# A two-layer transformer kernel: its schedule placed anew, the causal mask as a product, a norm moved into another loop, and VectorE's order within a place

**Profile.** One profiled execution on the slowest core, in us unless ns is written; L12 is line 12 of the kernel. 1 busy time (PEld: TensorE's weight loads), 2 busy tenths in 40 slices (PEclk: granted clock), 3 DMA queues, 4 the chain that ended last, 5 costly groups with the idle time before them and its releaser, 6 DMA issues.

```text
span 1141.3 us, 15875 instructions; the slowest of 8 cores (1132.2 to 1141.3 us)
## 1 busy us (share of the span) xinstructions
PE 1018.0 (89%) x4952; PEld 478.0 (42%) x5050; DVE 509.9 (45%) x958; ACT 398.3 (35%) x661; POOL 47.8 (4%) x68
## 2 busy tenths in 40 slices
PE   3658878698989898989988999999999999899997
PEld 1324444344444444444434444444444444344443
DVE  1365847567584758674543123522334113422122
ACT  2345354563646455544442112221123112221111
POOL 1002000000000000000014000000000000000000
PEclk9888999899999999999999999999999999899999
DMA  8929771642434761525576997520043102410001
GB/s 158 175 38 179 127 155 40 121 121 56 111 84 121 130 157 47 122 83 107 119 181 123 179 165 150 143 74 1 7 110 111 33 1 58 108 56 1 1 28 65
DMA packets 121732, 109.59 MB, mean 96 GB/s; under 512 B 80051, under 2 KB 96436, under 8 KB 121652
## 3 DMA queue, kind: packets, MB, share of 16 engines
q1 hardware_dynamic: 100452, 71.33, 23.9%
q0 software_dynamic: 21200, 37.24, 20.4%
HBM read 97.56 MB, written 25.17 MB: 108 GB/s over the span
## 4 chain that ended last, share of the span: by engine, by line
PE 65%; DVE 11%; DMA 9%; issue 7%; ACT 6%; SPq 1%; DVEq 0%; ACTq 0%; POOL 0%; another core or an unknown queue 0%; POOLq 0%
PE pb L619 26%; PE pb L633 9%; PE pb L538 7%; DMA arena<-arena 4%; PE pb L560 4%; DMA arena<-xT 3%; DVE st L793 3%; PE pb L570 3%; PE pb L545 3%; PE pb L388 2%; PE pb L526 2%; DVE arena L887 2%; PE pb L436 1%; DMA arena<-wkT 1%; PE pb L424 1%
## 5 line engine op out<-in xcount | busy, mean ns | idle before, releaser
L619 PE MATMUL pb<-arena 128*128 128x512 bf16 x1504 | 331.3, 379 | 5.9 <-DVE arena L1026 2.4
L619 PEld LDWEIGHTS pb<-arena 128*128 128x128 bf16 x1536 | 149.8, 98 | 186.8 <-issue 7.2
L1026 DVE SCALAR_TENSOR_TENSOR arena<-pb,arena 128x512 bf16<-128x512 f32 x96 | 66.1, 691 | 247.0 <-PE pb L619 232.1
L633 PE MATMUL pb<-arena 128*128 128x512 bf16 x753 | 168.8, 383 | 8.3 <-DVE arena L954 7.5
L767 ACT ACTIVATE arena<-pb 128x512 bf16<-128x512 f32 x96 | 57.0, 597 | 252.9 <-PE pb L619 252.8
L538 PE MATMUL pb<-arena 128*128 128x512 bf16 x504 | 121.2, 383 | 12.3 <-DMA arena<-arena 8.0
L793 DVE BATCH_NORM_STATS2 st<-arena 128x6 f32<-128x512 f32 x192 | 123.5, 685 | 11.3 <-DVE arena L905 2.1
L988 DVE TENSOR_TENSOR arena<-arena 128x512 f32<-128x512 f32 (+2 forms) x136 | 87.3, 642 | 75.6 <-ACT arena L712 68.6
L633 PEld LDWEIGHTS pb<-arena 128*128 128x128 bf16 x768 | 75.6, 99 | 100.8 <-issue 12.4
L712 ACT ACTIVATE arena<-pb 128x512 bf16<-128x512 f32 (+2 forms) x144 | 78.3, 558 | 57.1 <-PE pb L424 43.9
L538 PEld LDWEIGHTS pb<-arena 128*128 128x128 bf16 x512 | 49.7, 98 | 72.2 <-issue 16.1
(11 more groups left out here) (115 smaller groups left out, 816.3 us busy)
## 6 DMA issues: line engine op xcount, KB each, us to landing
arena<-x SPq DMA_DIRECT2D x32, 512.0 KB
arena<-wgu POOLq DMA_DIRECT2D x23, 512.0 KB, 13.6
x2d<-arena SPq DMA_DIRECT2D x32, 256.0 KB, 2.8
y<-arena SPq DMA_DIRECT2D x16, 512.0 KB, 2.9
arena<-xT POOLq DMA_DIRECT2D x7, 1024.0 KB, 21.9
arena<-wdT POOLq DMA_DIRECT2D x3, 2048.0 KB, 61.2
od<-arena SPq DMA_DIRECT2D x32, 128.0 KB
arena<-od SPq DMA_DIRECT2D x16, 256.0 KB
```

Of the source, the lines that this page charges most:

```text
L619: mm = t.matmul(bank[:], wsb[:, ch, :], x3T[q % 2][:, ch, :], start=(ch == 0), stop=(ch == 7))
L633: mm = t.matmul(bank[:], hs[h][:, 128 * j:128 * (j + 1)], wd_blk[h // 8][:, h % 8, 512 * half:512 * (half + 1)], start=(h == 0), stop=(h = ...
L1026: v.scalar_tensor_tensor(hs[h], pb[2 * (f % 2) + 1][:], INV127, gs[f % 2], OP.mult, OP.mult).then_inc(hs_sb, 1)
```

**Starting point.**

- Time, median of 3 runs: 1143.15 us (1141.26 to 1147.23)
- Profiled execution: its own time: 1142.8 us
- Its span, slowest core (core 4): 1141.3 us (8 cores: 1132.2 to 1141.3)
- TensorE busy (matmul): 1018.0 us, 89%
- VectorE, ScalarE busy: 509.9 us, 398.3 us
- Mean granted TensorE clock of core 4: 0.974

**Task.**

```
x = L0_attn_x                                     # [4, 4096, 1024]
x = layernorm(x + softmax(causal(x Wq (x Wk)^T / sqrt(128))) (x Wv) Wo)
g = top-2 gates from token 0 of x                 # 8 experts of rank 64
x = layernorm(x + (x + sum_e g_e (x A_e^T) B_e^T))
Q, K, V = x W_Q, x W_K, x W_V                     # 1024 wide
O = ((Q K^T) * 0.99^(t-s) for s <= t) V           # retention
x = layernorm(x + O^T reshaped to [T, 1024])
x = layernorm(x + (silu(x wg^T/127) * (x wu^T/127)) wd^T/127)   # hidden 3072
```

**Modification.** The places are laid anew: the first part has R0 = 55 places, with the attention windows, projections, norms, expert products and M products at other places. The causal mask of the diagonal blocks is added to the scores by a product of the identity with a tile of -1e30, where VectorE multiplied the exponentials by a mask. VectorE takes its softmax sum of a place behind the place's other work. The third norm's two pairs of tiles are summed inside the gate products, at the products given by `LN3_H`. The second half of wkT is loaded ahead of the expert gather, the first residual tiles wait for another load of xT, and gathers 4 to 7 stand earlier in GpSimd's queue, two of them now ahead of the w_down loads.

```diff
-R0 = 38
-BEGIN = (0, 4, 10, 16, R0 + 2, R0 + 31, R0 + 66, R0 + 107)
-DONE = (3, 10, 16, 26, R0 + 31, R0 + 66, R0 + 107, R0 + 154)
+R0 = 55
+B_EARLY = (0, 3, 10, 22)
+D_EARLY = (3, 10, 17, 30)
+B_LATE = (-7, 29, 62, 104)
+D_LATE = (26, 62, 102, 152)
+P_EARLY = (1, 2, 3, 7, 8, 9, 16, 17, 19)
+P_LATE = (-13, -12, -10, 15, 17, 19, 50, 52, 54, 90, 92, 95)
...
-WO = (-38, -37, -36, -35, -34, -33, -32, -31)
-LN1 = -28
-MID = -20
-BS = (-18, -17, -16, -15, -11, -10, -9, -8)
-LN2 = (-13, -6)
+WO = (-42, -41, -39, -37, -36, -35, -34, -33)
+LN1 = -32
+MID = -21
+BS = (-20, -19, -18, -17, -13, -12, -11, -10)
+LN2 = (-14, -9)
 LN3 = NP - 19
-WO_0 = (9, 9, 10, 10, 11, 11, 12, 12)
-LN1_0 = (11, 15)
-X1_0 = 18
-GATES = 12
-MID_0 = 24
-BS_0 = (25, 25, 26, 26, 29, 29, 30, 30)
-LN2_0 = (28, 32)
-X2_0 = (35, 36)
-M_AT = tuple(range(19, 35))
+LN3_H = ((4, 18), (8, 17), (8, 17))
+WO_0 = (14, 14, 14, 15, 16, 17, 19, 20)
+LN1_0 = (17, 22)
+X1_0 = 23
+GATES = 22
+MID_0 = 30
+BS_0 = (36, 39, 40, 41, 42, 45, 45, 45)
+LN2_0 = (41, 46)
+X2_0 = (52, 53)
+M_AT = (24, 25, 26, 27, 28, 29, 30, 31, 32, 33, 36, 39, 40, 41, 42, 44)
...
                 q0 = max(0, 128 * (j - 4 * k))
-                t.matmul(pb[n % 2][:, q0:512], KT[:, 128 * j:128 * (j + 1)],
-                         QT[k % 2][:, q0:512], start=True, stop=True).then_inc(sc_mm, 1)
+                diag = j >= 4 * k
+                mm = t.matmul(pb[n % 2][:, q0:512], KT[:, 128 * j:128 * (j + 1)],
+                              QT[k % 2][:, q0:512], start=True, stop=not diag)
+                if diag:
+                    mm = t.matmul(pb[n % 2][:, q0:q0 + 128], ident[:], negm, start=False, stop=True)
+                mm.then_inc(sc_mm, 1)
...
-                if j >= 4 * k:
-                    t.wait_ge(mk_sb, j + 1)
-                else:
-                    t.wait_ge(ex_sb, n + 1)
+                t.wait_ge(ex_sb, n + 1)
...
             for p in range(NP):
-                for k, j in steps_at(p):
-                    ...
-                    v.wait_ge(ex_sb, n + 1)
-                    if j >= 4 * k:
-                        v.tensor_tensor(pr[:, q0:q0 + 128], pr[:, q0:q0 + 128], maskA[:, 0:128],
-                                        OP.mult).then_inc(mk_sb, 1)
-                        v.wait_ge(mk_sb, j + 1)
-                    ...
                 for key in r_groups(p):
                     group(key)
...
                         if p == ln2_at(w, h):
                             neg_bias(nb2[:], mv2[:, :, 0], rs2[:], ln2_rs, 2 * w + h + 1, ln2_nb)
+                for k, j in steps_at(p):
+                    ...
+                    v.wait_ge(ex_sb, n + 1)
+                    if j == 0:
+                        ...
+                        v.tensor_copy(acc[k % 2], pr).then_inc(acc_sb, 1)
+                    else:
+                        v.wait_ge(acc_sb, n)
+                        a = acc[k % 2][:, q0:512]
+                        v.tensor_tensor(a, a, pr[:, q0:512], OP.add).then_inc(acc_sb, 1)
...
                     v.scalar_tensor_tensor(hs[h], pb[2 * (f % 2) + 1][:], INV127, gs[f % 2], OP.mult,
                                            OP.mult).then_inc(hs_sb, 1)
-                    if h == 20 and q < 3:
-                        ln3_sums(q + 1, 0)
-                if q < 3:
-                    ln3_bias(q + 1, 0)
-                    ln3_sums(q + 1, 1)
-                    ln3_bias(q + 1, 1)
+                    for i in range(2):
+                        if q < 3 and h in (LN3_H[q][i], LN3_H[q][i] + 1):
+                            ln3_sum(4 * (q + 1) + 2 * i + h - LN3_H[q][i])
+                        if q < 3 and h == LN3_H[q][i] + 2:
+                            ln3_bias(q + 1, i)
...
             cast(wkT_s[:, :, lo], cols(wkT[:, lo]), ld_wkT[0])
+            cast(wkT_s[:, :, hi], cols(wkT[:, hi]), ld_wkT[1])
             g.wait_ge(idx_sb, 2)
             for dst, src, done in ((a_s, a_n, ld_a), (b_s, b_n, ld_b)):
                 g.indirect_dma_start(out=dst, out_offset=None, in_=src[:, :],
...
-            cast(wkT_s[:, :, hi], cols(wkT[:, hi]), ld_wkT[1])
             cast(wqT_s[:, :, hi], cols(wqT[:, hi]), ld_wqT[1])
...
                         g.wait_ge(x3_st[i], 16)
+                    gather(4)
+                    gather(5)
...
-            gather(4)
-            gather(5)
+            gather(6)
+            gather(7)
             wd_rows = wdT.rearrange("(b c p) f -> b p c f", b=3, c=8)
             g.wait_ge(sp_sb, 56)
             cast(wd_blk[0], wd_rows[0], ld_wd[0])
...
-            s.wait_ge(ld_x[1], 16)
+            s.wait_ge(ld_x[0], 16)
             for j in range(4):
                 s.dma_start(out=x0[j], in_=x[128 * j:128 * (j + 1), :]).then_inc(ld_res0, 16)
```

More of the change, by code:

```diff
@@ L27 @@
 KB = 1024
-R0 = 38
-BEGIN = (0, 4, 10, 16, R0 + 2, R0 + 31, R0 + 66, R0 + 107)
-DONE = (3, 10, 16, 26, R0 + 31, R0 + 66, R0 + 107, R0 + 154)
+R0 = 55
[5 more added lines that the diff above has]
+P_LATE = (-13, -12, -10, 15, 17, 19, 50, 52, 54, 90, 92, 95)
+BEGIN = B_EARLY + tuple(R0 + i for i in B_LATE)
+DONE = D_EARLY + tuple(R0 + i for i in D_LATE)
+PLACED = P_EARLY + tuple(R0 + i for i in P_LATE)
+PROJ = (None,) + tuple(PLACED[3 * i:3 * i + 3] for i in range(7))
 FLUSH = (3, 7)
-PROJ = (None, (1, 2, 3), (7, 8, 9), (13, 14, 15)) + tuple((DONE[w - 1] - 12, DONE[w - 1] - 10, DONE[w - 1] - 8)
-                                                          for w in (5, 6, 7))
-PROJ = PROJ[:4] + ((R0 - 4, R0 - 3, R0 - 2),) + PROJ[4:]
 NP = R0 + 8 * NG
@@ L287, in build_F @@
         acc = (acc, at(o_sb, 2 * KB, F32))
-        oT = (oT[0], oT[1], at(o_sb - 4 * KB, KB), at(o_sb - 2 * KB, KB), oT[0], oT[1], oT[0], oT[1])
+        oT = (oT[0], oT[1], at(o_sb - 4 * KB, KB), at(o_sb - 3 * KB, KB), oT[0], oT[1], oT[0], oT[1])
+        negm = at(o_sb - 2 * KB, 256)
         assert pos[0] == 206 * KB, pos[0]
@@ L356, in build_F @@
                       [sem(f"m_ev{i}") for i in range(2)], m_order())
-        sc_mm, ex_sb, mk_sb, acc_sb, pv_mm, ot_sb = map(
-            sem, ("sc_mm", "ex_sb", "mk_sb", "acc_sb", "pv_mm", "ot_sb"))
+        sc_mm, ex_sb, acc_sb, pv_mm, ot_sb = map(
+            sem, ("sc_mm", "ex_sb", "acc_sb", "pv_mm", "ot_sb"))
         bn1, ln1_mv, ln1_rs, ln1_nb, x1_sb = map(sem, ("bn1", "ln1_mv", "ln1_rs", "ln1_nb", "x1_sb"))
@@ L423, in score @@
                 q0 = max(0, 128 * (j - 4 * k))
-                t.matmul(pb[n % 2][:, q0:512], KT[:, 128 * j:128 * (j + 1)],
-                         QT[k % 2][:, q0:512], start=True, stop=True).then_inc(sc_mm, 1)
+                diag = j >= 4 * k
+                if n == 0:
+                    t.wait_ge(cst_dve, 5)
+                mm = t.matmul(pb[n % 2][:, q0:512], KT[:, 128 * j:128 * (j + 1)],
[3 more added lines that the diff above has]
+                mm.then_inc(sc_mm, 1)
             def pv(k, j):
@@ L441, in rowsum @@
                 if k == 0:
-                    t.wait_ge(cst_dve, 4)
+                    t.wait_ge(cst_dve, 5)
                 m_ring.wait_free(t, ("rs", k))
@@ L767, in act_prog @@
                     s.activation(gs[f % 2], pb[2 * (f % 2)][:], AF.Silu, scale=INV127).then_inc(gs_sb, 1)
-                if q < 3:
-                    ln3_act(s, rstd, q + 1, 0)
-                    ln3_act(s, rstd, q + 1, 1)
+                    for i in range(2):
+                        if q < 3 and h == LN3_H[q][i] + 2:
+                            ln3_act(s, rstd, q + 1, i)
                 for j in range(3):
@@ L919, in neg_bias, with ln3_sum @@
                 v.scalar_tensor_tensor(dst, mean, -1.0, rs, OP.mult, OP.mult).then_inc(done, 1)
[L921 to L939, removed]
+            def ln3_sum(f):
+                q, i = f // 4, f % 2
+                v.wait_ge(o_ld[f % 4], 16 * (q + 1))
+                v.wait_ge(g_ld[f % 4], 16 * (q + 1))
+                if f < 2:
+                    v.wait_ge(x2_sb, 32)
+                elif f % 4 < 2:
+                    v.wait_ge(x3_sb, 4 * q)
+                    if q >= 2:
+                        v.wait_ge(y_st[i], 16 * (2 * q - 2))
+                else:
+                    v.wait_ge(x3_sb, f - 1)
+                v.tensor_tensor(yb[i], o_tile(f), res_tile(f), OP.add).then_inc(y3_sb, 1)
+                v.wait_ge(y3_sb, f + 1)
+                stats(yb[i], st2[:, i, :], bn3)
+                if i:
+                    v.wait_ge(bn3, 2 * f + 2)
+                    v.bn_aggr(mv2[:, 0, :], st2[:, 0, :])
+                    v.bn_aggr(mv2[:, 1, :], st2[:, 1, :]).then_inc(ln3_mv, 1)
             def ln3_bias(q, p):
@@ L968, in dve_prog @@
             v.tensor_scalar(ident[:], yb[1][:, 0:128], 0.0, None, OP.is_equal).then_inc(cst_dve, 1)
+            v.tensor_scalar(negm, yb[1][:, 0:128], 0.0, -1e30, OP.is_lt, OP.mult).then_inc(cst_dve, 1)
             v.tensor_scalar(maskA, yb[1][:, 0:512], 0.0, None, OP.is_ge).then_inc(cst_dve, 1)
-            v.wait_ge(cst_dve, 4)
+            v.wait_ge(cst_dve, 5)
             for p in range(NP):
```

(36 more changed lines are left out.)

**Forecast.** TensorE was taken to bound the kernel, leaving 123 us of idle time to win; -12 - 6 - 5 + 3 - 7.5 + 5 = -22.5 us gave about 1121 us, range 1103 to 1141.

**Effect.** The edit saved 1.4% of the run time.

The changed kernel takes 1128.16 us (median of 4 runs) where the kernel before takes 1142.57. In some executions of any of these kernels part of the cores show a lower granted clock and take longer: the ratios leave out the longest of them (here 1145.49 us), and with w_down ahead of the gathers cores 4 and 5 are left out of the split, while two such executions of four remain in its median and ratio. The ratio is 0.9856, 95% interval 0.9813 to 0.9899, so about 16 us less: a gain clear of the noise, but of 1.4%. The profiled execution took 1127.23 us; its slowest core is core 6, with a span of 1125.7 us and a mean granted clock of 0.973.

A forecast was written before the change was run, and what follows sets the result against it.

The forecast's parts named there:

- the last stage: Last stage: third norms inside the gate products win 7.5 us at the seam; w_down loads perhaps 5 us late.
- The second half of wkT, loaded ahead of the expert gather: Early stage: load no longer waits for the gates; 12 of its 16.0 us won, since the later residual delays norm and gates.
- The wait for x2: Early stage: window 1's x2 comes some places earlier relative to its use; 6 of 9.1 us of waiting won.
- VectorE's new order: Two-layer stage: VectorE empties product banks before its softmax sum; 5 us of TensorE's waits for VectorE won.
- the mask products: Two-layer stage: 32 products that add the mask cost about 3 us on TensorE.
- The third norm inside the gate products: Last stage: third norms summed inside the gate products free VectorE at the seam; 7.5 us won.
- w_down was to land about 5 us late: Last stage: w_down loads follow two waiting gathers, start 25 to 30 us later and land perhaps 5 us late.

**Why the prediction was right in sum, and which terms were off.**

The forecast was 1121 us, 22.5 less than before; measured were 1128.16 us, a ratio of 0.9856 (0.9813 to 0.9899), which is about 16 us less. The direction and the bounding engine were right: on core 7, whose products are all in both traces, the span is 20.9 us shorter, and 15.7 of these are time in which TensorE stands idle. The main cause of the outcome: the stretch from the first Q product to the first gate product takes 31.6 us less, and the first quarter's gate products take 18.4 us more. The first stage, up to the first Q product, takes 4.7 us more, and the second to fourth quarters and the down products 8.3 us less.

That the sum came near is partly luck, since its terms erred in both directions. Ahead of the gate products it had 20 us, 12 of them in the first stage, and 26.9 were won, all behind the first stage; for the last stage it had a gain of 2.5 us, and 10.1 were lost.

- **The second half of wkT, loaded ahead of the expert gather, was to win 12 of the 16 us that it had in the chain.** This step had its mechanism wrong. In the chain of waits of the kernel before, 16.0 us is the time for which that load was under way; TensorE had other products meanwhile and waited for it only 1.7 us on core 4, and 2.0 at most on any core (`L526` makes M):

```profile
PE pb L526 <- DMA arena<-wkT: 1.7, 1, 1.7
```

  So there were no 12 us to win, and the first stage got 4.7 us longer: on core 7 TensorE has 624 products in it instead of 603, 16 of them for the mask, and is busy for 104.3 us instead of 99.0. The load's new place is needed all the same, because of the other new places. With that load put back behind the gather in the otherwise changed kernel TensorE waited 13.1 us for it and the gate products began 11.2 us later; with the new places alone on the kernel before it waited 14.5 us.
- **The wait for x2 was to give 6 us.** It was 8.0 us and has gone. It went with the new places alone, too, and stayed (8.5 us) when only VectorE's order and the mask were changed.
- **VectorE's new order was to give 5 us, and the mask products to cost 3.** The two alone, on the old places, brought the gate products forward by 9.0 us, at a ratio of 0.9871 (0.9835 to 0.9908): nearly the whole net gain of the change. With the new places, taking back the order cost about 3 us between the first Q product and the gate products, though VectorE's sums then waited 77.7 us for exponentials. So such waiting, 68.6 us before the change, was mostly VectorE's own slack. The price of the mask products by themselves was not measured.
- **The stretch from the first Q product to the first gate product, forecast to gain 8 us (6 for x2, 5 for the order, 3 lost to the mask), gained 31.6.** On core 7 TensorE's waits in it sum to 42.2 us before and 20.1 after, and its busy time fell from 426.2 to 416.5 us, at a granted clock of 0.98 before and 1.00 after. With the new places alone the waits sum to 20.3 us, with the order and the mask alone to 38.7. The new places made this gain, and the sum had no term for them beyond the 6 us of x2.
- **The parts of the 26.9 us ahead of the gate products.** New places alone 2.7, order and mask alone 9.0, the wkT load 11.2 (taken back from the changed kernel): together 22.9. Each is a difference of single profiled executions, which vary by some 3 us for the same program. The remaining 4 us have no run; the first residual tiles' load was not tried by itself.
- **The third norm inside the gate products was to free the seam ahead of the down products: 7.5 us.** 8.3 us measured; the down products wait 0.8 us instead of 8.3.
- **w_down was to land about 5 us late.** This term was mis-sized: in its place stand 18.4 us, and they came by another way. The loads were issued 24.6 us into the gate products (forecast: near 20) and landed in time, at 685.5 us at the latest, before the first down product at 696.3. But together with the gate and up weights ahead of them they filled the DMA engines while the third norm's chain needed them: two tile transposes took 25.0 and 24.9 us (median 3.2 over the run), the next tile came late, VectorE waited 16.5 us for it in front of a gate product's multiplication, and TensorE stood for 14.2 us. With one twelfth of w_down loaded instead of all of it, the first quarter took 85.1 us instead of 101.6, and the whole 1111.04 us; so 16.5 of the 18.4 us are the price of the full load, although the first transpose still took 22 us behind the other weights. With the w_down loads issued ahead of the two gathers it got worse (108.4 us): a gather behind them in the queue landed after 73 us. Would w_down have been late if the norm had not held the down products up? An estimate: with the 85.1 us they would have begun at 679.7, and they need the last third of w_down 16 products, or about 3.5 us, later, near 683, so some 2 us before it landed; no run shows it.

The prediction looked at when the moved load would land, and not at what would cross its path: the norm it had counted as a gain was moved into the very stretch in which the load runs. In the kernel before, that norm's transposes began at 708 us, after the load had landed (694.6 us at the latest).

**To carry to other kernels.**

A load that is moved has two prices: when it lands, and what every small transfer in its stretch then takes. Before placing a chain of small dependent transfers (store, transpose, reload, gather) under compute, look at the DMA share of that stretch; at 1.0 a transpose took 25 us instead of 3. An entry in a chain of waits tells how long something was under way, not what its removal wins: read what the bounding engine itself waited for it (16.0 us in the chain here, 1.7 us of TensorE's waiting). And parts of a change need not add up: these places brought 2.7 us alone, and the load order that went with them was worth 11.2 us on top of them.

**What the hardware showed.**

A transposing copy of a 128 by 1024 bf16 tile within SBUF landed after 3.2 us (median of the run) and took 25 us beside converting loads at 92% of the DMA engines; the plain store of the same tile went from 2.5 us (median from 560 to 700 us) to 10.5 us in the stretch from 620 to 680 us. In that stretch the queue of the transposes moved 2636 packets and 1.50 MB, that of the large loads 3843 packets and 8.96 MB: the packets are shared far more evenly than the bytes. While the first transpose was under way (623 to 648 us) it was 1200 packets against 1474. The Trainium skill, "DMA: Bandwidth & Descriptors", section "Queues, rings and completion order", says that a DMA engine goes round its queues packet by packet; these counts agree with it. The Trainium skill, "Advanced Engine Details and Errata", section "X-Bar Transpose (TRN2)", says that transposing DMAs are as fast as regular ones; by 24.9 against 10.5 us this does not hold here beside a full queue of large loads, while the two medians above (3.2 and 2.5 us) are near each other.

TensorE's granted clock was 1.00 from 594.6 to 660 us, 0.83 in the 25 us that hold the stop of 14.2 us, and 0.77 from 685 to 696 us; of its two levels, 1.2 and 2.4 GHz, the lower thus held for part of these stretches, and the first 16 products took 5.69 us where 15 took 3.61 soon after: about 2 us on top of the stop.
